# One opening stage of a decoder layer in place of three: token load, convolution taps and first layer norm

### What does this kernel compute?

```python
def _layernorm(x, axis=-1, eps=1e-05):
    m = jnp.mean(x, axis=axis, keepdims=True)
    v = jnp.var(x, axis=axis, keepdims=True)
    return (x - m) / jnp.sqrt(v + eps)

def _short_conv(x, w):
    K = w.shape[-1]                      # 4
    xp = jnp.pad(x, ((0, 0), (K - 1, 0), (0, 0)))
    y = sum((xp[:, j:j + x.shape[1], :] * w[:, j] for j in range(K)))
    return _silu(y)

# hidden_states = _layernorm(x)
q_in = _short_conv(hidden_states @ q_w.T, q_cw)
k_in = _short_conv(hidden_states @ k_w.T, k_cw)
v_in = _short_conv(hidden_states @ v_w.T, v_cw)
beta = jnp.maximum(jax.nn.sigmoid(hidden_states @ b_w.T), 1e-06)
...
x = x + attention(_layernorm(x))
x = x + cross_attention(_layernorm(x), ctx_768)
x = x + sparse_experts(_layernorm(x))
```

### What was edited?

The first two stages and the preparation of the taps become one stage. Tokens arrive in four parts with a semaphore each, the first part ahead of the projection weights and the others behind them; the raw expert loads are issued next, and the store of the split filter comes last. VectorE takes the statistics of each part as it lands and works on the taps in between. The layer norm's loops are unrolled, and the split of the filter sits behind the first groups (ScalarE) and at the end (VectorE) of the stage. The wait for the filter's store moves into the FIR stage. The projection stage begins with its products. The layer norm of the second sublayer keeps its own function.

```diff
         self.w_nat = sb("w_nat", [P, 3, D], F32)
         self.cw = sb("cw", [P, 3, TAPS], F32)
         self.b_w = sb("b_w_nat", [H, D], F32)
+        self.wc_hi = sb("wc_hi", [P, TAPS, QKV], F16)
+        self.wc_lo = sb("wc_lo", [P, TAPS, QKV], F16)
...
-def load(nc, g, w):
-
+def load_and_normalise(nc, g, w):
+
+    GROUP = 4
+    GROUPS = TILES // GROUP
+    PIECES = 4
+    PER = TILES // PIECES
     with ExitStack() as ctx:
+        sb = lambda n, s, d: ctx.enter_context(nc.sbuf_tensor(n, s, d))
         sem = lambda n: g.semaphore(nc, n)
-        x_loaded, pool_steps = sem("x_loaded"), sem("const_steps")
+        w_nat, cw, b_w, wc_hi, wc_lo = g.w_nat, g.cw, g.b_w, g.wc_hi, g.wc_lo
+        w_tap = sb("w_tap", [P, TAPS, 3, D], F32)
+        b_tap = sb("b_tap", [H, D], F32)
+        stats = sb("ln1_stats", [P, TILES, 6], F32)
+        mean_var = sb("ln1_mean_var", [P, TILES, 2], F32)
+        rstd = sb("ln1_rstd", [P, TILES], F32)
+        shift = sb("ln1_shift", [P, TILES], F32)
+        xn = sb("ln1_xn", [P, 2, GROUP, D], F32)
+        pw = [ctx.enter_context(nc.psum_tensor(f"pw{j}", [P, 512], F32)) for j in range(2)]
+        pt = [ctx.enter_context(nc.psum_tensor(f"ln1_pt{k}", [P, GROUP * P], F32)) for k in range(2)]
+        x_loaded = [sem(f"x_loaded{n}") for n in range(PIECES)]
+        const_clear, ident_ready, rows_masked = sem("const_clear"), sem("ident_ready"), sem("rows_masked")
+        eps_ready, taps_ready, tap_turned = sem("eps_ready"), sem("taps_ready"), sem("tap_turned")
+        tap_hi_ready, weights_ready = sem("tap_hi_ready"), sem("weights_ready")
+        dve_steps, var_ready, root_ready = sem("ln1_dve_steps"), sem("ln1_var_ready"), sem("ln1_root_ready")
+        scales_ready, turned = sem("ln1_scales_ready"), sem("ln1_turned")
+        normed = sem("ln1_normed_even"), sem("ln1_normed_odd")
+        hi_ready, lo_ready = sem("ln1_hi_ready"), sem("ln1_lo_ready")
         block = ctx.enter_context(nc.Block())
+        of_group = lambda x, i: x[:, i * 2:i * 2 + 2, PAD:PAD + L]
+        bank = lambda k: pt[k][:].rearrange("p (b l) -> p b l", l=L)
+        taps = [(j, QKV if j == TAPS - 1 else 3 * D) for j in range(TAPS)]
 
         @block.sync
         def _(sp):
             x_view = w["x"].rearrange("b (h p) d -> p (b h) d", p=P)
-            for n in range(4):
-                sp.dma_start(g.x[:, 8 * n:8 * n + 8, :], x_view[:, 8 * n:8 * n + 8, :]).then_inc(x_loaded, 16)
+
+            def fetch_x(n):
+                sp.dma_start(g.x[:, PER * n:PER * n + PER, :], x_view[:, PER * n:PER * n + PER, :]
+                             ).then_inc(x_loaded[n], 16)
+
+            fetch_x(0)
             g.fetch_qkv_weights(sp, w)
+            fetch_x(1)
+            fetch_x(2)
+            fetch_x(3)
             g.fetch_fir_taps(sp, w)
+            g.fetch_raw_experts(sp, w)
             g.store_fir_taps(sp)
-            g.fetch_raw_experts(sp, w)
-            sp.wait_ge(x_loaded, 64)
-            sp.wait_ge(g.fir_stored, 16)
-
-        @block.scalar
-        def _(act):
-            act.wait_ge(g.fir_fetched, 16)
-            nc.scalar.activation(g.fir_row[:, 0:SEG], g.fir_raw[:], ACT.Copy, scale=W_SCALE).then_inc(g.fir_high, 1)
+
+        @block.gpsimd
+        def _(pool):
+            nc.gpsimd.memset(g.ident[:], 0.0).then_inc(const_clear, 1)
+            nc.gpsimd.memset(g.causal[:], 1.0).then_inc(const_clear, 1)
+            pool.wait_ge(const_clear, 2)
+            nc.gpsimd.affine_select(out=g.ident[:], in_=g.ident[:], compare_op=ALU.not_equal, fill=1.0,
+                                    base=0, pattern=[[-1, P]], channel_multiplier=1).then_inc(ident_ready, 1)
+            nc.gpsimd.memset(g.xt_hi[:, :, 0:PAD], 0.0)
+            nc.gpsimd.memset(g.xt_lo[:, :, 0:PAD], 0.0)
+            for c in range(CT):
+                rows = g.causal[C * c:C * c + C, :]
+                if c:
+                    pool.wait_ge(rows_masked, c)
+                nc.gpsimd.affine_select(out=rows, in_=rows, compare_op=ALU.is_ge, fill=0.0, base=0,
+                                        pattern=[[1, C]], channel_multiplier=-1).then_inc(rows_masked, 1)
+            pool.wait_ge(ident_ready, 1)
+            pool.wait_ge(rows_masked, CT)
+            nc.gpsimd.tensor_scalar(g.ident16[:], g.ident[:], 1.0, None, ALU.mult)
 
         @block.vector
         def _(dve):
+            step = Chain(dve, dve_steps)
+            nc.vector.memset(g.eps5[:], 1e-5).then_inc(eps_ready, 1)
+            nc.vector.memset(g.eps6[:], 1e-6)
             nc.vector.memset(g.fir_row[:, 2 * SEG:ROW], 0.0).then_inc(g.fir_low, 1)
+
+            def statistics(n):
+                dve.wait_ge(x_loaded[n], 16)
+                for t in range(PER * n, PER * n + PER):
+                    step(nc.vector.bn_stats(stats[:, t, :], g.x[:, t, :]))
+
+            def tap_low(j, n):
+                dve.wait_ge(tap_hi_ready, j + 1)
+                nc.vector.tensor_tensor(wc_lo[:, j, 0:n], pw[j % 2][:, 0:n], wc_hi[:, j, 0:n],
+                                        ALU.subtract).then_inc(weights_ready, 1)
+
+            statistics(0)
+            dve.wait_ge(g.qkv_fetched, 16 * 7)
+            for j in range(TAPS):
+                for n in range(3):
+                    last = nc.vector.tensor_scalar(w_tap[:, j, n, :], w_nat[:, n, :], cw[:, n, j:j + 1],
+                                                   W_SCALE, ALU.mult, ALU.mult)
+                if j == TAPS - 1:
+                    last = nc.vector.tensor_scalar(b_tap[:], b_w[:], W_SCALE, None, ALU.mult)
+                last.then_inc(taps_ready, 1)
+            statistics(1)
+            tap_low(*taps[0])
+            tap_low(*taps[1])
+            statistics(2)
+            tap_low(*taps[2])
+            tap_low(*taps[3])
+            statistics(3)
+            step.settle()
+            for t in range(TILES):
+                last = step(nc.vector.bn_aggr(mean_var[:, t, :], stats[:, t, :]))
+            step.settle()
+            dve.sem_inc(var_ready, 1)
+            dve.wait_ge(root_ready, 1)
+            step(nc.vector.reciprocal(rstd[:], rstd[:]))
+            step.settle()
+            nc.vector.scalar_tensor_tensor(out=shift[:], in0=mean_var[:, :, 0], scalar=-1.0, in1=rstd[:], op0=ALU.mult,
+                                           op1=ALU.mult).then_inc(scales_ready, 1)
+
+            def normalise(t):
+
+                for m in range(GROUP):
+                    tile = t * 2 * GROUP + m
+                    last = nc.vector.tensor_scalar(xn[:, 0, m, :], g.x[:, tile, :], mean_var[:, tile, 0:1],
+                                                   rstd[:, tile:tile + 1], ALU.subtract, ALU.mult)
+                last.then_inc(normed[0], 1)
+
+            def low(i, k):
+                dve.wait_ge(hi_ready, i + 1)
+                nc.vector.tensor_tensor(of_group(g.xt_lo, i), bank(k), of_group(g.xt_hi, i),
+                                        ALU.subtract).then_inc(lo_ready, 1)
+
+            normalise(0)
+            for t in range(GROUPS // 2):
+                if t < GROUPS // 2 - 1:
+                    dve.wait_ge(turned, t * 2 + 1)
+                    normalise(t + 1)
+                for k in range(2):
+                    low(t * 2 + k, k)
             dve.wait_ge(g.fir_high, 1)
             nc.vector.scalar_tensor_tensor(out=g.fir_row[:, SEG:2 * SEG], in0=g.fir_raw[:], scalar=W_SCALE,
                                            in1=g.fir_row[:, 0:SEG], op0=ALU.mult,
                                            op1=ALU.subtract).then_inc(g.fir_low, 1)
 
-        @block.gpsimd
-        def _(pool):
...
+        @block.tensor
+        def _(pe):
+            pe.wait_ge(ident_ready, 1)
+            for j in range(TAPS):
+                pe.wait_ge(taps_ready, j + 1)
+                if j >= 2:
+                    pe.wait_ge(weights_ready, j - 1)
+                for n in range(3):
+                    last = nc.tensor.transpose(pw[j % 2][:, n * D:(n + 1) * D], w_tap[:, j, n, :], g.ident[:])
+                if j == TAPS - 1:
+                    last = nc.tensor.transpose(pw[j % 2][:, 3 * D:QKV], b_tap[:], g.ident[0:H, 0:H])
+                last.then_inc(tap_turned, 1)
+            for i in range(GROUPS):
+                k = i % 2
+                pe.wait_ge(normed[k], i // 2 + 1)
+                if i >= 2:
+                    pe.wait_ge(lo_ready, i - 1)
+                for m in range(GROUP):
+                    last = nc.tensor.transpose(pt[k][:, m * P:m * P + P], xn[:, k, m, :], g.ident[:])
+                last.then_inc(turned, 1)
+
+        @block.scalar
+        def _(act):
+            for j, n in taps:
+                act.wait_ge(tap_turned, j + 1)
+                nc.scalar.activation(wc_hi[:, j, 0:n], pw[j % 2][:, 0:n], ACT.Copy).then_inc(tap_hi_ready, 1)
+            act.wait_ge(eps_ready, 1)
+            act.wait_ge(var_ready, 1)
+            nc.scalar.activation(rstd[:], mean_var[:, :, 1], ACT.Sqrt, bias=g.eps5[:]).then_inc(root_ready, 1)
```

(65 more changed lines are left out.)

### What does the profiler show before the change?

How to read it: one execution, slowest core, us unless ns; L and a number is a source line. 1 busy time by engine, 2 the same in 40 slices (tenths; PEclk the granted TensorE clock), 3 DMA queues, 4 the chain that set the end, 5 groups by cost and what they waited for, 6 DMA issues and landing times. The chain is left out here.

```text
span 1325.2 us, 30889 instructions
## 1 busy us (share of the span) xinstructions
PE 830.5 (63%) x11018; PEld 612.8 (46%) x11018; DVE 899.0 (68%) x1914; ACT 564.1 (43%) x1070; POOL 486.6 (37%) x453
## 2 busy tenths in 40 slices
PE   0697663026564479958801476778778545898891
PEld 0354542025453246636701354555555545666661
DVE  2544877969997654662288857998998766555555
ACT  1565441037676743334412343444434523444443
POOL 0033444940200012434566031222222436777771
PEclk9999555569895579978855768998999656999996
DMA  7011000012220256630000030000000110111117
GB/s 207 16 64 47 1 0 1 0 52 100 79 88 1 103 185 226 229 100 1 0 0 0 0 128 1 0 0 0 0 0 0 34 32 23 51 51 51 52 52 202
DMA packets 63649, 72.19 MB, mean 54 GB/s; under 512 B 7192, under 2 KB 52272, under 8 KB 63072
## 3 DMA queue, kind: packets, MB, share of 16 engines
q1 hardware_dynamic: 59040, 61.98, 14.3%
q0 software_dynamic: 4544, 9.32, 2.4%
HBM read 43.36 MB, written 13.24 MB: 43 GB/s over the span
## 5 line engine op out<-in xcount | busy, mean ns | idle before, releaser
L1750 POOL TENSOR_TENSOR xes<-xes,xrs 128x1024 f32<-128x1024 f32 x33 | 62.7, 1901 | 193.3 <-DVE xrs L1835 193.3
L2167 ACT ACTIVATE fh<-ff 128x512 f32<-128x512 f32 x71 | 42.4, 597 | 104.5 <-PE ff L79 104.5
L2128 POOL DMA_INDIRECT ff_y<-fys,fto_row x71 | 75.6, 1065 | 25.8 <-issue 18.0
L1787 ACT ACTIVATE xpt<-xturned 128x1024 f16<-128x1024 f32 x32 | 32.7, 1023 | 122.1 <-PE xturned L1928 122.1
L2115 POOL DMA_INDIRECT fxg<-ff_rows,ffrom_row x71 | 69.3, 976 | 25.7 <-issue 20.7
L2326 DVE COPY fys<-ff 128x128 f32<-128x128 f32 x71 | 20.7, 291 | 72.9 <-PE ff L2417 72.9
L1928 PE MATMUL xturned<-ident,xes 128*128 128x128 f32 x256 | 37.1, 291 | 51.5 <-POOL xes L1750 51.5
L77 PE MATMUL ff<-fxb,expert_w 128*128 128x128 f16 x284 | 65.2, 229 | 0.0
L79 PE MATMUL ff<-fxb,expert_w 128*128 128x128 f16 x284 | 65.1, 229 | 0.0
L2401 PE MATMUL ff<-fone_hot,fb1h 128*128 x284 | 63.5, 224 | 0.6
L78 PE MATMUL ff<-fxb,expert_w 128*128 128x128 f16 x284 | 62.9, 221 | 0.0
(11 more groups left out here) (480 smaller groups left out, 3715.3 us busy)
## 6 DMA issues: line engine op xcount, KB each, us to landing
toep<-fir_rows SPq DMA_DIRECT2D x32, 646.0 KB, 4.6
expert_halves<-expert_half SPq DMA_DIRECT2D x8, 512.0 KB, 2.6
s_vb<-vb SPq DMA_DIRECT2D x16, 256.0 KB, 2.3
s_ak<-ak SPq DMA_DIRECT2D x16, 256.0 KB, 2.3
wide_ak<-arena SPq DMA_DIRECT2D x16, 256.0 KB, 2.3
expert_w<-expert_halves SPq DMA_DIRECT2D x4, 1024.0 KB, 9.0
arena<-ff_y SPq DMA_DIRECT2D x8, 512.0 KB, 7.2
x_tok<-in_x SPq DMA_DIRECT2D x4, 512.0 KB, 6.1
```

What stands on the lines that cost most here:

```text
L1750: nc.gpsimd.tensor_tensor(p, p, rs[:, k].unsqueeze(2).to_broadcast([P, XH, SKV]), ALU.mult).then_inc(p_ready, 1)
L2128: nc.gpsimd.indirect_dma_start(y_store.ap(), bass.IndirectOffsetOnAxis(to_row[:, b:b + 1], axis=0), ys[:, b % YBUF], None).then_inc(scatte ...
```

### How long did it take before?

| what | value |
|---|---|
| time, median of 3 runs | 1326.3 us |
| time of the profiled execution | 1327.3 us |
| its span in the profile | 1325.2 us |
| granted TensorE clock, mean | 0.804 |
| busy: PE, DVE, ACT, POOL | 830.5, 899.0, 564.1, 486.6 us |
| token loads: issue of all four, from issue to landing | 4.03 us, 6.1 us (median) |
| layer norm statistics, all 32 tiles | 6.29 us, from 23.83 us |
| low halves of the taps' weights | four, 0.56 us each |
| first product of the projection | 57.02 us |

### What was predicted before the run?

The prediction took the serial opening as the bound, with VectorE setting its pace in the new stage. The first product moves from 57.0 to 37.5 us, 19.5 us less, giving 1307 us, range 1299 to 1314 us.

### What happened to the run time?

The edit saved 1.8% of the run time.

The changed kernel takes 1303.86 us (median of four runs, 1303.09 to 1304.99) beside 1326.8 us for the kernel before (median of four, 1323.09 to 1327.61): a ratio of 0.9824, 95% interval 0.981 to 0.9838. That is 22.9 us less; 19.5 us were forecast.

What follows compares the result with a forecast made beforehand.

Steps and rivals of the forecast that it cites:

- The bound: Opening, until the first projection product at 57.02 us: a serial chain, with VectorE held only because SyncE must issue expert loads.
- VectorE's part of the sum: New opening stage: 13.6 us of statistics, taps and aggregation from 5 us on, with one or two waits done near 20 us.
- The waits that were added for caution: New opening stage: one or two waits of VectorE from 5 us on, beside its 13.6 us, to be done near 20 us.
- The root and the scales: Opening, behind VectorE's statistics and aggregation: the root and the scales take 1 us more.
- The normalising loop and the end: End of opening: loop keeps 15.2 us, ending near 36 us; filter's low half 0.5 us and meeting about 0.5 us follow.
- The loads: Opening: tokens land from near 5 to near 13 us; expert loads begin at about 9 us, in by 30 us.
- The projection and all behind it keep their lengths: From the first product of the projection on: no change in length.
- The way to a slower kernel: Projection: TensorE's clock halves for half of its 62 us, costing 31 us and giving 1338 us; chance of slower 0.03.
- from the first product on TensorE is full: Projection: TensorE has no idle time from its first product, 63 products in 10 us.
- A product that starts earlier moves all that follows by as much: From the projection's first product on: an earlier start shifts everything behind it equally, here by 19.5 us.

### Why was the prediction right, and which of its terms were off?

**The bound.** The prediction said that until the first product of the projection, at 57.02 us, the kernel is a serial chain, that VectorE is held until 23.8 us only because SyncE has to issue the expert loads ahead of a meeting, and that a product that starts earlier moves all that follows. Right in the main, and this is the main cause of the result: in the changed kernel VectorE starts its statistics at 5.01 us in place of 23.83 us, and the first product starts at 36.31 us in place of 57.02 us. That is 20.7 of the 22.9 us by which the medians differ. With the expert loads alone moved out of the first stage of the old kernel the first product came at 48.83 us and the time fell to 1319.08 us. With the expert loads issued last in the changed kernel every engine stood until SyncE was done at 46.6 us: first product at 47.46 us, 1314.19 us. The word "only" was too strong. The issue of the expert loads accounts for 8.2 of the 18.8 us by which the statistics moved: without it the old kernel still started them at 15.64 us, behind the landing of the filter's store and a meeting, and with neither of these but one wait for all tokens they started at 12.55 us.

**Where the 20.7 us come from.** Four kernels make a ladder of first products: 57.02 us before; 48.83 us with the expert loads moved (8.2 us); 42.40 us with the merged stage, the tokens in parts and the filter's store at the end, but the taps still prepared ahead of the products (6.4 us more, although ScalarE's table load came onto the path in this step; 1308.77 us in all); 36.31 us with the taps in the opening too (6.1 us more). The preparation of the taps had taken 8 us on the path; it takes 4.7 us of VectorE now, and of these only 1.6 us show, mainly because VectorE would have waited 2.2 us for tokens without them. The separate semaphores are worth 7.5 us in the changed kernel: with one wait for all four parts, ahead of the statistics and the taps alike, the statistics began at 12.55 us and the first product at 43.86 us.

**VectorE's part of the sum.** Forecast were 13.6 us of work with a wait or two, from 5 to 20 us. Measured were 12.9 us, from 5.01 to 17.9 us, with no wait of note. The waits that were added for caution are the larger part of the error, 1.4 of 2.1 us; the other 0.7 us is mostly that the groups overlap a little (0.5 us in all) where their durations were added.

**The root and the scales: mis-sized.** Forecast was 1 us, as before the change; measured were 2.3 us, from 17.9 to 20.19 us. ScalarE's load of the table for the square root, 1.28 us, used to run while VectorE took the statistics (it started at 23.79 us and was over long before the variances). In the changed code two waits stand directly ahead of the square root, for a constant and for the variances, and the load came behind both: it started at 18.05 us, and the root at 19.34 us. With the wait for the constant moved ahead of the taps, so that one wait alone stood there, the load ran at 13.69 us and the first product started at 35.13 us, 1.2 us earlier. The Trainium skill, page "ScalarE activation tables: per-element evaluation and per-set limits", section "What a function is on this engine", puts two functions in different sets one load of 1283 ns apart; the trace agrees, with 1.28 us.

**The normalising loop and the end.** Forecast were 15.2 us for the loop and 1 us behind it, rounded up to 1.5; measured 14.5 us (20.19 to 34.68 us; the loop is now unrolled, but no run tells what that alone brings) and 1.6 us. All terms together gave 37.5 us for the first product and the trace has 36.31 us. That this is so close is in part luck: the 2.1 us too many for VectorE covered the 1.3 us for the table load, which the sum did not have.

**The loads.** The first tokens were forecast near 5 us and the last near 13 us: VectorE started at 5.01 us, and with one wait for all parts at 12.55 us. The expert loads were to begin at about 9 us and be in by 30 us: they began at 8.71 us, and the traffic ended at about 25.5 us.

**"The projection and all behind it keep their lengths": off by 2 to 3 us.** The work is the same, the time is not. Behind the first product the profiled execution before took 1268.2 us and the one after 1265.0 us. In two neighbouring stretches, from the gate stage to the start of the cross attention, the same 1091 products kept TensorE busy for 95.9 us before and 92.8 us after, and the stretches took 198.0 and 194.7 us. The difference is one of TensorE's clock: in the first stretch 48 products of 256 columns start 0.21 us apart, at a granted clock of 0.50, in the kernel before, and 32 in the changed one, while the others start 0.11 us apart; in the second stretch, too, some 30 products more run at the slow spacing before. Six further kernels were profiled, each with one thing changed, and all run this code unchanged. Three took 194.7 to 194.8 us there, with 31 or 32 of these slow products, and three 198.0 to 198.8 us, with 47 or 48. Among the latter are the changed kernel with nothing but an idle stage in front (198.2 us) and the old kernel with the expert loads moved (198.0 us). So the changed stage does not bring this by itself. What decides how many products an execution has at the lower clock stays open; no run here isolates it. Over all eight profiles the time behind the first product lies between 1263.8 and 1269.5 us, so the 2 to 3 us are within what one profile differs from another. Single runs of one kernel lie as far apart: with a single wait for the tokens they took 1310.0 and 1310.92 us beside 1315.15 and 1316.2 us.

**The way to a slower kernel.** It was that the clock would fall within the projection, for 31 us. It did not: 63 products in 10 us with a granted clock of 1.00 before and after. The projection does begin at half its rate, by the spacing of its products, but it did so before the change too (4.8 us, and 4.2 us after it), so "from the first product on TensorE is full" holds from there on.

**A product that starts earlier moves all that follows by as much.** This held to about a microsecond: with an idle stage ahead of the changed kernel the first product came 26.6 us later and the kernel took 27.6 us more.

### What carries over to other kernels?

A meeting waits for the engine that issues DMAs too: 12 loads that nobody needed for another 30 us held every engine for 8 us, and put last in a stage they held them for 11 us. Issue such loads early, from a queue that has nothing to do, and let no other engine's start depend on it. When a wait for data is cut into parts, put the independent work between the parts: 4.7 us of it cost 1.6 us here. And look, when such a chain gets tight, for what had been hidden in its old waits, as the table load was.

### What did the runs show of the hardware?

TensorE began the projection at half its rate in all eight kernels profiled, while the column of the granted clock says 1.00: the products of 384 columns start 0.32 us apart at first and 0.16 to 0.17 us apart later. These two spacings are the two levels of 1.2 and 2.4 GHz, for 384 columns. The engine had been idle for 1.5 to 14 us just before. The Trainium skill, page "TensorE: Matmul & The Clock Gate", section "Wait — 56ns, not 53.3ns?", gives a spacing of the columns over 1.2 GHz at the low level and over 2.4 GHz plus about 2.5 ns at the high one. An estimate from this page is 0.320 and 0.163 us for 384 columns, and the trace agrees. The same page, section "Seeing it yourself", warns that the recorded clock events have been seen to be unreliable, and the trace agrees here too, with 1.00 beside a spacing of 0.32 us. Later in the kernel before, at 614.8 us, the granted clock of 0.50 does go with the slow spacing, 0.21 us for 256 columns; so look at the spacing of the starts as well.

How long this slow stretch lasted, and the time from the first product to the first operation of GpSimd in the next stage:

| kernel | slow stretch, us | to GpSimd's first operation, us |
|---|---|---|
| before | 4.8 | 73.0 |
| changed | 4.2 | 72.8 |
| changed, table load moved | 5.8 | 73.6 |
| changed, behind an idle stage | 2.6 | 72.0 |
| changed, taps back in the projection | 2.8 | 72.1 |
| before, expert loads moved | 3.2 | 72.3 |
| changed, expert loads last | 3.2 | 72.2 |
| changed, one wait for all tokens | 5.1 | 73.1 |

Half of the slow stretch is lost: less that half, the last column is 70.6 or 70.7 us in every row. So an opening that is a microsecond shorter can give part of it back here.
